# Quantisation by masks and diagonal matrices in place of a ladder of dependent steps, in the prologue of a four-layer kernel

## Chip, cores and metric

The kernel runs on one core of a Trainium2 chip, as one program in one launch. The metric is device time in microseconds; lower is better. The engines are TensorE (PE), VectorE (DVE), ScalarE (ACT), GpSimd (POOL) and SyncE (SP), which issues most of the DMAs.

## What is computed

Four residual layers on x of shape (8, 128, 512), in fp32:

```python
# layer 0
cb = codebook / jnp.clip(jnp.max(jnp.abs(codebook)), 1e-08)      # 8 levels
delta = lora_B @ lora_A * (LORA_ALPHA / LORA_RANK)                # rank 64
normalized = (weight + delta).reshape(O, I // GROUP, GROUP) / jnp.exp(scale_log)
thresholds = (cb[:-1] + cb[1:]) * 0.5
quantized = cb[jnp.searchsorted(thresholds, normalized, side='left')]
x = x + x @ ((quantized * scale).reshape(O, I) + delta).T
# layer 1: dense plus a low-rank adapter per batch entry
x = x + (x @ W1.T + bias + s[b] * (x @ a[b].T) @ b_[b].T)
# layer 2: attention, 32 query heads, 8 key heads, keys and values from a paged cache
# layer 3: x @ (W + b's mask of signs), with a coefficient per batch entry
```

The change touches only what happens before layer 2: how `quantized` is found, and the order of the work around it.

## The kernel before

Every fp32 product on TensorE is made of three fp32r products: each operand is split into a rounded part (names ending in H) and a rest (L). ScalarE makes the H with a copy that rounds, and the L is a subtraction, on VectorE or GpSimd.

The program has three blocks, each ending in a barrier of all engines: a prologue (`program`, L971 to L1432), the attention loop over 64 steps (`attention`, L91) and the last layer (`last_layer`, L639). Each engine executes its own list in the order in which it is written; semaphores join them.

The prologue folds layers 0 and 1 into matrices. The 512 x 512 weight stands as four tiles W[:, t, :] of 128 x 512.

- TensorE makes the low-rank part of each tile (pM, L1185); ScalarE copies it scaled to DL (L1073), VectorE adds it to W (`weigh`, L1308), ScalarE divides by the scale of each group of 128 (`normalise`, L1080), giving NR; tile 0 is divided on VectorE (L1312).
- The ladder finds the level. Of the seven thresholds (`edge`) the highest comes first: (NR > edge) * step (L1326). Then, six times, ScalarE adds the next step as a bias (`add_leaf`, L1090) and VectorE forms (NR > edge) * that (`cut_step`, L1330). After that one operation adds the lowest level and multiplies by the scale Z (L1333), and `sum_w` (L1339) adds DL, which has the identity on its diagonal. Two tiles are in flight at a time.
- ScalarE rounds W to WH (`round_w`, L1095), VectorE makes WL (`low_w`). The same is done to layer 1's weight: r_raw, RH, RL.
- TensorE multiplies: pM = R * W over the four tiles (L1194 to L1212), with the adapter's part pA between; from these come MH, ML, AH, AL.
- Then come the products with x, in two halves of 512 tokens (`half(hf)`): `x2_main(hf, o)` for four output blocks o, `low(hf)` for the adapter's low-rank rows into the one bank pL. VectorE multiplies these rows by the selected scaling (`low_rows`, L1407), ScalarE rounds them to loH, VectorE makes loL, and `x2_low(hf, o)` adds them to the block. ScalarE writes the blocks back to xTs (`x2_block`, L1144), and TensorE turns them into rows (`turn_rows`, L1249).
- Beside that run the angles of the rotary tables (`angle`, VectorE), sine on ScalarE (L1159, L1161), the tables themselves on GpSimd (`tables`, L1049), and the first nine chunks of attention weights: DMA by SP, rounding on ScalarE (`round_chunk`, L1108), rests on VectorE (`low_chunk`). SP also issues three sets of 16 page copies (`copy_pages`, L84), and the barrier waits for that issue.

PSUM has eight banks: four pM, pA, pL and two of p_rows (pT in the code), which the kernel before uses in `turn_rows` alone.

Of the kernel before, what the change touches and what calls it, by code (L numbers as in the profile page):

```python
# [5 lines left out]
FP32 = mybir.dt.float32  # L6
# [3 lines left out]
ALU = mybir.AluOpType  # L10
# [39 lines left out]
BANK = [0, 1, 0, 1, 0]  # L50

# [754 lines left out]
def program(nc, xT, seqlens, adapter, table, coeff, mask, codebook, w0, scale_log, loraA, loraBT,  # L806
# [26 lines left out]
    with outer:  # L833
# [22 lines left out]
        with prep:  # L856
# [15 lines left out]
            loH = sbuf(c, "loH", [P, HALF_TOKENS], F32R)  # L872
            loL = sbuf(c, "loL", [P, HALF_TOKENS], F32R)
# [9 lines left out]
            cbt = sbuf(c, "cbt", [P, 6, 8])  # L883
            sel = sbuf(c, "sel", [P, B])
# [15 lines left out]
            leaf = qB[:, :, :].rearrange("p b d -> p (b d)").rearrange("p (t i) -> p t i", t=2)  # L900
# [6 lines left out]
            lo_f = W[:, 0, :]  # L907
# [19 lines left out]
            (dv, pl, ident_ok, iota_ok, cuts_in, cuts_ok, inv_ok, pos_ok, delta_ok, scaled, summed, normed, lifted, one_ok,  # L927
             r_diag, r_hi, r_lo, ab_hi, ab_lo, x_hi, x_lo, stepped, leaf_ok, w_ok, w_hi, w_lo, m_done, m_hi, m_lo, a_done, a_hi, a_lo,
# [3 lines left out]
                "normed", "lifted", "one_ok", "r_diag", "r_hi", "r_lo", "ab_hi", "ab_lo", "x_hi", "x_lo", "stepped", "leaf_ok",  # L932
# [9 lines left out]
            step = cbt[:, 3, :]  # L942

# [59 lines left out]
            def _(pool):  # L1003
# [497 lines left out]
```

## Time and profile before

| | us |
|---|---|
| median of 3 runs | 1269.32 (1268.02 to 1269.87) |
| the profiled execution | 1268.86, span 1266.7 |
| PE busy | 1200.2 (95%) |
| DVE busy | 983.8 (78%) |
| POOL busy | 841.8 (66%) |
| ACT busy | 796.4 (63%) |

The span is the time between the first and last instruction of the profiled execution; 2.2 us lie around it. Busy shares are averages over stages with different limits. In the views, a row of the timeline gives the start, the duration, engine, line, operation, what is written and read, and in brackets how long the engine was idle before it and what ended that. A matmul's duration overlaps that of the next one, so the rate is read from starts. PEclk is the granted TensorE clock as a share of 2.4 GHz.

### The profile page before, as it was taken

To read this page: it belongs to the slowest core of one execution; us is meant where nothing else is said; L and a number is where in the kernel's file an instruction comes from. 1 tells how busy PE (TensorE), PEld (TensorE's weight loads), DVE (VectorE), ACT (ScalarE), POOL (GpSimd) and SP (SyncE) were. 2 spreads that over 40 slices of the span, in tenths; PEclk is the share of its full clock that TensorE was granted. 3 is DMA by queue.
4 is the path that set the end of the run, shared out by engine and by line. 5 is a ranking of instruction groups with operands and counts; after the bars stand their busy time and mean duration, and the time that the engine had idled before them with its cause. 6 is when DMAs were issued, how large, how long until landed. Compare 5 with 4: busy or idle time off the path is not lost. (4 is left out here: it accounts for less than half of the span.)

```text
span 1266.7 us, 30623 instructions
## 1 busy us (share of the span) xinstructions
PE 1200.2 (95%) x6872; PEld 1035.7 (82%) x6872; DVE 983.8 (78%) x2200; ACT 796.4 (63%) x1648; POOL 841.8 (66%) x1257
## 2 busy tenths in 40 slices
PE   2777899999999999999999999999999999999978
PEld 0566688888888888888888888888888888888757
DVE  6772688888888888888888888888888888888633
ACT  5544566666666666666666666666666666666544
POOL 2242777777777777777777777777777777777511
PEclk9988999999999999999999999999999999999999
DMA  5212333223333332333333223333332233332045
GB/s 174 76 55 59 81 85 77 74 79 84 85 85 84 84 82 67 83 84 84 84 85 84 70 75 84 84 85 84 85 84 68 79 83 85 84 84 55 1 148 192
DMA packets 234854, 106.60 MB, mean 84 GB/s; under 512 B 152657, under 2 KB 218450, under 8 KB 234706
## 3 DMA queue, kind: packets, MB, share of 16 engines
q1 hardware_dynamic: 233680, 106.20, 32.2%
q10 hardware_dynamic: 1154, 0.18, 0.1%
q8 instruction: 8, 0.13, 0.0%
q14 instruction: 12, 0.10, 0.0%
HBM read 104.20 MB, written 35.65 MB: 110 GB/s over the span
## 5 line engine op out<-in xcount | busy, mean ns | idle before, releaser
L342 ACT ACTIVATE prob<-scores,bias,q_inv 128x640 f32<-128x640 f32 x256 | 227.1, 887 | 297.9 <-DVE bias L437 297.9
L411 DVE TENSOR_TENSOR ptL<-turned,ptH 128x512 fp32r<-128x512 f32 x320 | 220.7, 690 | 104.4 <-ACT ptH L335 101.5
L431 DVE CUSTOM_DVE_ANT_0 scores<-scores,late 128x640 f32<-128x640 f32 x256 | 211.9, 828 | 42.7 <-PE scores L61 33.7
L259 POOL TENSOR_SCALAR prob<-prob,den_inv 128x640 f32<-128x640 f32 x256 | 206.2, 806 | 15.0 <-DVE den_inv L442 12.2
L335 ACT CAST ptH<-turned 128x512 fp32r<-128x512 f32 x320 | 179.3, 582 | 25.5 <-PE turned L537 25.5
L537 PE MATMUL turned<-ident,prob 128*128 128x128 f32 x1280 | 192.0, 272 | 0.0
L537 PEld LDWEIGHTS turned<-ident,prob 128*128 128x128 f32 x1280 | 159.9, 141 | 27.2 <-DVE ptL L411 0.6
L61 PE MATMUL p_q<-wH,xH 128*128 (+1 forms) x512 | 178.0, 348 | 2.8 <-DVE xL L411 2.3
L61 PE MATMUL scores<-kH,qH 128*128 128x320 f32 x512 | 170.8, 334 | 3.7 <-ACT prob L342 2.6
L61 PE MATMUL p_q<-wH,xL 128*128 (+1 forms) x512 | 173.0, 338 | 0.0
L61 PE MATMUL p_q<-wL,xH 128*128 (+1 forms) x512 | 172.7, 337 | 0.0
L61 PE MATMUL scores<-kL,qH 128*128 128x320 f32 x512 | 158.9, 310 | 0.0
L61 PE MATMUL scores<-kH,qL 128*128 128x320 f32 x512 | 158.4, 309 | 0.0
L61 PE MATMUL p_o<-ptH,vH 128*128 128x512 f32 x320 | 147.6, 461 | 2.4 <-DVE ptL L411 1.9
L61 PE MATMUL p_o<-ptL,vH 128*128 128x512 f32 x320 | 126.5, 395 | 0.0
L61 PE MATMUL p_o<-ptH,vL 128*128 128x512 f32 x320 | 126.3, 395 | 0.0
L306 POOL TENSOR_TENSOR q_u<-q_u,q_w 128x512 f32<-128x512 f32 x64 | 83.9, 1310 | 55.0 <-DVE q_u L480 55.0
L61 PEld LDWEIGHTS scores<-kH,qH 128*128 128x128 f32 x512 | 96.9, 189 | 22.1 <-issue 11.0
L312 POOL TENSOR_SCALAR q_mean<-q_sums 128x4 f32<-128x4 f32 x64 | 12.4, 194 | 148.8 <-DVE q_sums L497 148.8
L61 PEld LDWEIGHTS p_q<-wH,xH 128*128 128x128 f32 x512 | 97.3, 190 | 11.4 <-DVE xL L411 2.5
L61 PEld LDWEIGHTS p_q<-wL,xH 128*128 128x128 f32 x512 | 97.2, 190 | 10.5
L61 PEld LDWEIGHTS p_q<-wH,xL 128*128 128x128 f32 x512 | 97.3, 190 | 7.9
(211 smaller groups left out, 2888.3 us busy)
## 6 DMA issues: line engine op xcount, KB each, us to landing
gathered<-in_kv_cache SPq DMA_DIRECT2D x1024, 32.0 KB, 2.1
wr<-in_wall SPq DMA_DIRECT2D x64, 320.0 KB, 3.3
k_raw<-gathered SPq DMA_DIRECT2D x64, 256.0 KB, 3.6
v_raw<-gathered SPq DMA_DIRECT2D x64, 256.0 KB, 4.1
raw_mask<-in_mask SPq DMA_DIRECT2D x8, 1024.0 KB, 5.6
xTs<-in_xT SPq DMA_DIRECT2D x2, 1024.0 KB, 11.1
out<-y SPq DMA_DIRECT2D x8, 256.0 KB, 2.1
r_raw<-in_wall SPq DMA_DIRECT2D x5, 320.0 KB, 3.1
```

Source lines behind the costliest of these rows:

```text
L61: return nc.tensor.matmul(o, l, r, start=start, stop=stop)
L259: done = Gp.tensor_scalar(prob[p][:, h, :], prob[p][:, h, :], den_inv[p][:, h:h + 1], 1.0, ALU.mult, ALU.mult)
L306: Gp.tensor_tensor(q_u[:, :, :], q_u[:, :, :], q_w[:, :, :], ALU.add).then_inc(q_ready, 1)
L312: Gp.tensor_scalar(q_mean[:, :], q_sums[:, :], 1.0, P * EPS, ALU.mult, ALU.add).then_inc(q_mean_ok, 1)
L335: A.copy(ptH[j % 3][:, :], turned[BANK[j]][:, :]).then_inc(pt_hi, 1)
L342: A.activation(prob[p][:, h, :].rearrange("p (a k) -> p a k", a=2), scores[h % 2][:, :, 0:HALF], ACT.Exp, bias=bias[p][:, h:h + 1], scale= ...
L411: return V.tensor_tensor(o, full, high.bitcast(FP32), ALU.subtract)
L431: V.tensor_tensor_reduce(out=s, in0=s, in1=late[:, :, :], scale=1.0, scalar=LOWEST, op0=ALU.subtract, op1=ALU.max, accum_out=row_max[:, h: ...
L537: last = nc.tensor.transpose(turned[BANK[j]][:, h * P:(h + 1) * P], prob[buffer][:, h, j * P:(j + 1) * P], ident[:, :])
```

## The change

Thresholds and steps stay the same. The level of a tile is now the sum over j of (NR > edge j) * step j, made by TensorE.

- VectorE makes the masks (NR > edge j), 0 or 1, for j = 0 to 3 and GpSimd those for j = 4 to 6, into spare parts of wH (even tiles) and wL (odd tiles).
- ScalarE makes seven diagonal tiles 128 x 128 that carry the steps, rounded; GpSimd seven that carry their rests. VectorE supplies the rests by two small operations ahead of the scale's exponential.
- TensorE adds up in a p_rows bank: 14 matmuls a tile (`codes`), 56 in all, between the low-rank products and the products R * W. VectorE decodes from PSUM (`decode`) and sums.
- The masks of tile t overwrite those of tile t - 2 and wait for `coded`; `codes(t)` overwrites the bank of tile t - 2 and waits for `decoded`.
- ScalarE's 24 biased additions go. The rests of x move from GpSimd to VectorE. VectorE's small index operations move from the ladder's gaps to behind the x rests. The first half of x is rounded between WH of tile 0 and WH of tile 1.
- `low(1)` moves ahead of `x2_low(0, 0)`; the two halves have lo_f, loH and loL of their own (in DL, RH and RL). On VectorE `low_rows(1)` moves from behind six chunk rests to between the two angles; on ScalarE `low_row(1)` moves likewise, and the two sines move ahead of `round_chunk(1)`.

Core of the diff:

```diff
+                for j in range(CUTS):
+                    Gp.tensor_scalar(diags[1][:, j, :], ident[:, :], step_rest[:, j:j + 1], 1.0, ALU.mult, ALU.mult
+                                     ).then_inc(diag_lo, 1)
...
+                    for j in range(CUTS_DVE, CUTS):
+                        Gp.tensor_scalar(masks[t % 2][:, j, :], NR[:, t, :], edge[:, j:j + 1], 1.0, ALU.is_gt, ALU.mult
+                                         ).then_inc(mask_pool, 1)
+
+                cut_masks(0)
+                cut_masks(1)
                 pool.wait_ge(in_r, 16)
...
-                pool.wait_ge(w_lo, C)
-                for hf in range(2):
-                    pool.wait_ge(x_hi, hf + 1)
-                    Gp.tensor_tensor(xL[:, :, half(hf)], xTs[:, :, half(hf)], xH[:, :, half(hf)].bitcast(FP32),
-                                     ALU.subtract).then_inc(x_lo, 1)
+                diagonal(0)
+                diagonal(1)
+                cut_masks(2)
+                diagonal(2)
+                cut_masks(3)
+                diagonal(3)
...
+                for j in range(CUTS):
+                    A.activation(diags[0][:, j, :], ident[:, :], ACT.Identity, scale=step[:, j:j + 1]).then_inc(diag_hi, 1)
...
                 low_row(0)
                 round_chunk(0)
-                round_chunk(1)
+                low_row(1)
                 x2_block(0, 0)
-                round_chunk(2)
-                round_chunk(3)
-                x2_block(0, 1)
                 act.wait_ge(trig_in, 1)
...
                 A.activation(trig[:, 1, :], trig[:, 1, :], ACT.Sin).then_inc(trig_out, 1)
+                round_chunk(1)
+                round_chunk(2)
+                x2_block(0, 1)
+                round_chunk(3)
                 x2_block(0, 2)
...
+                def codes(t):
+                    if t == 0:
+                        pe.wait_ge(diag_hi, CUTS)
+                        pe.wait_ge(diag_lo, CUTS)
+                    wait(pe, decoded, t - 1)
+                    for j in range(CUTS):
+                        if j < CUTS_DVE:
+                            pe.wait_ge(mask_dve, t * CUTS_DVE + j + 1)
+                        else:
+                            pe.wait_ge(mask_pool, t * (CUTS - CUTS_DVE) + j - CUTS_DVE + 1)
+                        matmul(nc, pT[t % 2][:, :], diags[0][:, j, :], masks[t % 2][:, j, :], j == 0, False)
+                        last = matmul(nc, pT[t % 2][:, :], diags[1][:, j, :], masks[t % 2][:, j, :], False, j == CUTS - 1)
+                    last.then_inc(coded, 1)
...
                 x2_main(0, 1)
+                low(1)
                 x2_low(0, 0)
...
-                low(1)
                 x2(1, 0)
...
+                def cut_masks(t):
+                    dve.wait_ge(normed, t + 1)
+                    if t >= 2:
+                        dve.wait_ge(coded, t - 1)
+                    for j in range(CUTS_DVE):
+                        V.tensor_scalar(masks[t % 2][:, j, :], NR[:, t, :], edge[:, j:j + 1], None, ALU.is_gt
+                                        ).then_inc(mask_dve, 1)
+
+                def decode(t):
+                    dve.wait_ge(coded, t + 1)
+                    V.scalar_tensor_tensor(grouped(W[:, t, :]), grouped(pT[t % 2][:, :]), cbt[:, 1, 0:1], per_group(Z, t),
+                                           ALU.add, ALU.mult).then_inc(decoded, 1)
+                    dve.wait_ge(decoded, t + 1)
                     dve.wait_ge(one_ok, t + 1)
...
+                cut_masks(2)
+                decode(0)
+                low_r(0)
+                cut_masks(3)
+                low_w(0)
+                decode(1)
+                for t in range(1, C):
+                    low_r(t)
+                decode(2)
+                low_w(1)
+                decode(3)
+                low_w(2)
+                low_w(3)
...
                 angle(0, 0.0, 0.0)
+                low_rows(1)
                 angle(1, 0.25, float(np.float32(np.pi / 2)))
                 for m in range(6):
                     low_chunk(m)
-                low_rows(1)
```

TensorE from its first instruction, before (kA holds the low-rank factors, pM the four banks of the low-rank parts and then of the products):

```order
L61 MATMUL pM0<-kA 128x512 [waits in_lora]
L61 MATMUL pM1<-kA 128x512
L61 MATMUL pM2<-kA 128x512
L61 MATMUL pM3<-kA 128x512
L61 MATMUL pM0<-RH,WH 128x512 [waits r_lo,r_hi,w_lo,summed,scaled]
L61 MATMUL pM0<-RH,WL 128x512
L61 MATMUL pM0<-RL,WH 128x512
```

and now (wH and wL hold masks and diagonals here):

```order
L63 MATMUL pM0<-kA 128x512 [waits in_lora]
L63 MATMUL pM1<-kA 128x512
L63 MATMUL pM2<-kA 128x512
L63 MATMUL pM3<-kA 128x512
L63 MATMUL p_rows0<-wH 128x512 [waits mask_dve,diag_lo,diag_hi]
L63 MATMUL p_rows0<-wH,wL 128x512
L63 MATMUL p_rows0<-wH 128x512 [waits mask_dve]
L63 MATMUL p_rows0<-wH,wL 128x512
```

Fifty-six such matmuls now stand between the low-rank products and the products R * W, which come behind the last of them with the same waits as before.

VectorE in the middle of the quantisation, before (qA holds the ladder's value, acc holds NR and DL, qB ScalarE's additions):

```order
L1330 SCALAR_TENSOR_TENSOR qA<-acc,cbt,qB 128x512 [waits lifted] x4
L1333 SCALAR_TENSOR_TENSOR qA<-qA,cbt,ex 128x512 [waits stepped]
L1330 SCALAR_TENSOR_TENSOR qA<-acc,cbt,qB 128x512 [waits lifted]
L1339 TENSOR_TENSOR W<-qA,acc 128x512 [waits one_ok,stepped]
L1330 SCALAR_TENSOR_TENSOR qA<-acc,cbt,qB 128x512 [waits lifted]
L1326 TENSOR_SCALAR qA<-acc,cbt 128x512 [waits w_ok,normed]
L1277 TENSOR_TENSOR WL<-W,WH 128x512 [waits w_hi]
L1277 TENSOR_TENSOR RL<-r_raw,RH 128x512 [waits r_hi]
L1330 SCALAR_TENSOR_TENSOR qA<-acc,cbt,qB 128x512 [waits lifted] x2
```

and now, from the masks of tile 2 to the decoding of tile 1:

```order
L1354 TENSOR_SCALAR wH<-acc,cbt 128x512 [waits coded,normed]
L1354 TENSOR_SCALAR wH<-acc,cbt 128x512 x3
L1359 SCALAR_TENSOR_TENSOR W<-p_rows0,cbt,ex 128x512 [waits coded]
L1363 TENSOR_TENSOR W<-W,acc 128x512 [waits one_ok,decoded]
L1301 TENSOR_TENSOR RL<-r_raw,RH 128x512 [waits r_hi]
L1354 TENSOR_SCALAR wL<-acc,cbt 128x512 [waits coded,normed]
L1354 TENSOR_SCALAR wL<-acc,cbt 128x512 x3
L1301 TENSOR_TENSOR WL<-W,WH 128x512 [waits w_hi]
L1359 SCALAR_TENSOR_TENSOR W<-p_rows1,cbt,ex 128x512 [waits coded]
L1363 TENSOR_TENSOR W<-W,acc 128x512 [waits one_ok,decoded]
```

The waits for ScalarE (lifted) between single steps have become waits for TensorE (coded) once a tile, and `decode` of tile 1 stands behind the masks of tile 3.

VectorE after the first half's low-rank rows, before (trig holds the angles):

```order
L1393 SCALAR_TENSOR_TENSOR trig<-qA,trig 128x512 [waits dv] x2
L1395 TENSOR_SCALAR trig<-trig 128x512 [waits dv]
L1396 TENSOR_SCALAR trig<-trig 128x512 [waits dv]
L1277 TENSOR_TENSOR wL<-wr0,wH 128x640 [waits c_hi]
L1277 TENSOR_TENSOR wL<-r_raw,wH 128x640 [waits c_hi] x3
L1277 TENSOR_TENSOR wL<-W,wH 128x640 [waits c_hi] x2
L1407 TENSOR_TENSOR W<-pL,sel 128x512 [waits low_lo,low_done]
L1277 TENSOR_TENSOR loL<-W,loH 128x512 [waits low_hi]
```

and now:

```order
L1419 SCALAR_TENSOR_TENSOR trig<-qA,trig 128x512 [waits dv] x2
L1422 TENSOR_SCALAR trig<-trig 128x512 [waits dv]
L1432 TENSOR_TENSOR acc<-pL,sel 128x512 [waits low_done]
L1301 TENSOR_TENSOR RL<-acc,RH 128x512 [waits low_hi]
L1415 TENSOR_SCALAR qA<-qA 128x512
L1416 TENSOR_SCALAR qA<-qA 128x512 [waits dv]
L1417 TENSOR_SCALAR qA<-qA 128x512 [waits dv]
```

The second half's low-rank rows (L1407, now L1432) have moved from behind the second angle and six chunk rests to between the angles.

## Rows read from the trace of the kernel before

**Rows 1.** Windows: stretch, length, then busy us and count of PE, PEld, DVE, ACT, POOL, PEclk, DMA.
```profile
39.30:61.70 22.40, 20.90 (x96) 17.63 (x96) 16.54 (x30) 13.90 (x19) 6.22 (x2) 0.92 0.33 104
61.70:83.80 22.10, 22.08 (x98) 17.95 (x97) 15.77 (x24) 9.94 (x15) 7.33 (x4) 1.00 0.19 57
83.80:90.20 6.40, 0.00 (x0) 0.00 (x0) 5.71 (x5) 1.25 (x2) 6.40 (x5) 0.69 0.18 58
90.20:110.20 20.00, 18.10 (x80) 14.60 (x80) 4.31 (x8) 8.10 (x14) 2.99 (x2) 0.84 0.06 15
110.20:1220.00 1109.80, 1092.00 (x6408) 950.86 (x6408) 898.30 (x2048) 720.12 (x1539) 801.13 (x1215) 1.00 0.31 78
```

**Rows 2.** Timeline of DVE, 14 to 55 us: start, duration, engine, line, operation.
```profile
14.05 0.54 DVE L1326 TENSOR_SCALAR qA<-acc,cbt 128x512 f32<-128x512 f32 x1
...
26.09 1.41 DVE L1330 SCALAR_TENSOR_TENSOR qA<-acc,cbt,qB 128x512 f32<-128x512 f32 x2 [0.33 <-ACT qB L1090]
...
28.96 0.68 DVE L1339 TENSOR_TENSOR W<-qA,acc 128x512 f32<-128x512 f32 x1
...
38.42 0.69 DVE L1277 TENSOR_TENSOR RL<-r_raw,RH 128x512 fp32r<-128x512 f32 x1
...
53.95 0.68 DVE L1277 TENSOR_TENSOR WL<-W,WH 128x512 fp32r<-128x512 f32 x1
```

**Rows 3.** Timeline of PE, 8 to 91 us.
```profile
8.90 7.19 PE L61 MATMUL pM<-kA 64*128 64x512 f32 x8 [8.90 <-DMA kA<-in_loraBT]
39.36 0.76 PE L61 MATMUL pM<-RH,WH 128*128 128x512 f32 x1 [23.27 <-DVE RL L1277]
...
40.78 0.63 PE L61 MATMUL pM<-RH,WH 128*128 128x512 f32 x1
41.20 0.63 PE L61 MATMUL pM<-RH,WL 128*128 128x512 f32 x1
...
45.04 0.51 PE L61 MATMUL pM<-RH,WL 128*128 128x512 f32 x1
...
54.69 0.50 PE L61 MATMUL pM<-RH,WH 128*128 128x512 f32 x1 [1.44 <-DVE WL L1277]
...
61.76 0.44 PE L61 MATMUL pM<-wH,MH 128*128 128x512 f32 x1
...
90.30 0.80 PE L61 MATMUL pM<-loH,bH 128*128 128x512 f32 x1 [6.52 <-DVE loL L1277]
```

**Rows 4.** Windows of PE alone: stretch, length, PE busy and count, PEclk, DMA.
```profile
55.30:58.70 3.40, 3.40 (x10) 0.53 0.60 201
```

**Rows 5.** DVE's groups by form, 0 to 110 us: count, busy, mean ns, idle before.
```profile
L1330 DVE SCALAR_TENSOR_TENSOR qA<-acc,cbt,qB 128x512 f32<-128x512 f32 x24 | 17.5, 750 | 4.7 <-ACT qB L1090 4.5
...
L1391 DVE TENSOR_SCALAR qA<-qA 128x512 f32<-128x512 f32 x2 | 0.9, 428 | 0.1
```

**Rows 6.** Tile vH from 110 us on: shortest, median, longest ns.
```profile
L250 POOL TENSOR_SCALAR vH<-v_raw x64: 618/622/628, 124.8 to 1190.4; 128x512 fp32r<-128x512 f32 x64
```

**Rows 7.** Timeline of DVE, 78 to 88 us.
```profile
78.53 0.82 DVE L1277 TENSOR_TENSOR wL<-wr,wH 128x640 fp32r<-128x640 f32 x1
...
83.67 3.68 DVE L1277 TENSOR_TENSOR wL<-W,wH 128x640 fp32r<-128x640 f32 x2
87.27 0.68 DVE L1407 TENSOR_TENSOR W<-pL,sel 128x512 f32<-128x512 f32 x1
```

**Rows 8.** Timeline of ACT, 78 to 81 us.
```profile
78.65 0.63 ACT L1161 ACTIVATE trig<-trig 128x512 f32<-128x512 f32 x1 [3.28 <-DVE trig L1396]
...
79.75 1.34 ACT L1108 CAST wH<-W 128x640 fp32r<-128x640 f32 x2
```

**Rows 9.** Timeline of POOL, first and last of the eight table products.
```profile
79.41 3.65 POOL L1049 TENSOR_TENSOR qA<-trig,nwq 128x512 f32<-128x512 f32 x2 [14.77 <-issue]
...
91.34 1.85 POOL L1049 TENSOR_TENSOR kB<-trig,nwk 128x512 f32<-128x512 f32 x1
```

**Rows 10.** Timeline of SP's queue: the third set of page copies.
```profile
83.49 11.77 SPq L84 DMA_DIRECT2D gathered<-in_kv_cache  x16
```

More of the change, by code:

```diff
@@ L906, in program @@
             b_raw = ab_space[:, D:2 * D]
-            lo_f = W[:, 0, :]
+            lo_f = [W[:, 0, :], DL[:, 0, :]]
+            masks = [w[:, 0:CUTS * D].rearrange("p (j i) -> p j i", j=CUTS) for w in (wH, wL)]
+            diags = [w[:, CUTS * D:CUTS * (D + P)].rearrange("p (j i) -> p j i", j=CUTS) for w in (wH, wL)]
             spare = slice(REGION + CHUNK, REGION + CHUNK + C * B * P)
@@ L1138, in low_row @@
                     act.wait_ge(low_f, hf + 1)
-                    wait(act, x2_done, hf * C)
-                    A.copy(loH[:, :], lo_f).then_inc(low_hi, 1)
+                    A.copy(loH[hf][:, :], lo_f[hf]).then_inc(low_hi, 1)
                 def x2_block(hf, o):
@@ L1192, in adapter @@
                     return last
+                def codes(t):
[11 more added lines that the diff above has]
+                    last.then_inc(coded, 1)
+                for t in range(C):
+                    codes(t)
                 for t in range(C):
@@ L1336, in sum_w, with low_r, low_x @@
-                def sum_w(t):
-                    dve.wait_ge(stepped, stepped_by(t, LEAVES + 1))
-                    dve.wait_ge(one_ok, t + 1)
-                    V.tensor_tensor(W[:, t, :], bare[:, t % 2, :], DL[:, t, :], ALU.add).then_inc(w_ok, 1)
+                def low_r(t):
+                    dve.wait_ge(r_hi, t + 1)
+                    rest(RL[:, t, :], r_raw[:, t, :], RH[:, t, :]).then_inc(r_lo, 1)
+                def low_x(hf):
+                    dve.wait_ge(x_hi, hf + 1)
+                    rest(xL[:, :, half(hf)], xTs[:, :, half(hf)], xH[:, :, half(hf)]).then_inc(x_lo, 1)
@@ new lines, in cut_masks @@
+                def cut_masks(t):
+                    dve.wait_ge(normed, t + 1)
+                    if t >= 2:
+                        dve.wait_ge(coded, t - 1)
[7 more added lines that the diff above has]
+                    dve.wait_ge(decoded, t + 1)
+                    dve.wait_ge(one_ok, t + 1)
+                    V.tensor_tensor(W[:, t, :], W[:, t, :], DL[:, t, :], ALU.add).then_inc(w_ok, 1)
@@ L1341, in _ @@
+                weigh(0)
+                dve.wait_ge(summed, 1)
+                V.tensor_tensor(grouped(NR[:, 0, :]), grouped(W[:, 0, :]), per_group(IV, 0), ALU.mult).then_inc(normed, 1)
+                weigh(1)
                 dve.wait_ge(cuts_ok, 1)
-                cut_step(0, 0)
+                cut_masks(0)
                 weigh(2)
+                cut_masks(1)
+                weigh(3)
                 dve.wait_ge(in_pages, 16)
@@ L1410, in low_rows @@
                     dve.wait_ge(low_hi, hf + 1)
-                    rest(loL[:, :], lo_f, loH[:, :]).then_inc(low_lo, 1)
+                    rest(loL[hf][:, :], lo_f[hf], loH[hf][:, :]).then_inc(low_lo, 1)
                 def low_chunk(m):
```

136 lines of the change are left out of this document (47 added, 89 removed).

## Prediction, made before the changed kernel was run

> **What bounds the kernel now.** I read the windows first. From 110.2 us on, TensorE is busy 1092 of 1109.8 us in the attention loop and the last layer [rows 1], whose code the change leaves alone; that stretch should come back as it was. The other 110 us are the prologue. It ends at a barrier of all engines, so what counts is when its last engine is done, and each microsecond off its longest chain is one off the span.
>
> The prologue has three places where TensorE isn't working at its full rate. First, it finishes the four low-rank products at 8.90 + 7.19 = 16.1 us and then waits 23.27 us for RL (VectorE, L1277) [rows 3]. In that hole VectorE and ScalarE climb the quantisation ladder: per tile, six dependent steps of 0.75 us on VectorE, each behind a ScalarE addition, then decoding and sum [rows 2, 5]. The ladder's last tile is ready at 53.95 us [rows 2]. Second, it has a hole of 6.52 us at 90.30 for loL [rows 3]: `low_rows(1)` stands behind six chunk subtractions in VectorE's order and begins at 87.27 [rows 7]. Third, the clock. Equal matmuls start 0.42 us apart at 40.78 and 41.20 (1.2 GHz) and last 0.63 us; the one at 45.04 is the first shorter one, 0.51 [rows 3]: 5.7 us at the low level after the long idle time. A hole of 1.44 us before 54.69 was followed by 3.4 us at a granted clock of 0.53 [rows 3, 4]; after the hole before 90.30 the clock is low for some 6 us (0.84 on average over 20 us) [rows 1, 3]. At the high level (2.4 GHz) the work goes at 22.1 / 98 = 0.2255 us a matmul [rows 1]; I use 0.2275, the spacing that 96 of them give over 61.76 to 83.6.
>
> I call T the moment at which the products with x begin: 61.76 now [rows 3]. After T come 48.4 us up to 110.2.
>
> **The change up to T.** It removes 24 ladder steps of 0.75 us, their 24 ScalarE additions and four first steps of 0.54 [rows 2, 5]. It adds 28 masks (16 on VectorE, 12 on GpSimd), seven diagonal tiles on each of ScalarE and GpSimd, two small VectorE operations, and 56 TensorE matmuls in front of the products.
>
> The small operations (steps rounded and their rest) push the chain of VectorE back by about 0.5 us. ScalarE's seven diagonals and its table load end near 11.9, so the first low-rank copy is late by 0.9; both meet at about 12.5. NR of tile 0 is ready at 14.0, as before, when the first ladder step began at 14.05 [rows 2]. None of this is on the path, since TensorE is with its low-rank products until 16.1; it is cover as long as the diagonals and first masks are there by then.
>
> A mask is one VectorE operation with one column operand and no second operation. The nearest row is the old first step, 0.54 with two column operands; with constants alone it is 0.43; with two inputs 0.75 [rows 2, 5]. I take 0.49, bounds 0.43 and 0.75. A GpSimd mask is near the rounding of 128x512, 0.622 us [rows 6]. Four and three a tile are 2.0 and 1.9 us, side by side. A bound from above is mutual hindrance: VectorE's subtraction of 128x640 takes 0.82 us alone and 3.68 / 2 = 1.84 while GpSimd multiplies [rows 7], and GpSimd's own go at 1.84 to 1.85 meanwhile [rows 9]. If masks only take turns, a tile costs 4 x 0.49 + 3 x 0.62 = 3.8 us.
>
> Here the Trainium skill bears on the change: SBUF — State Buffer, section "Who interferes with whom", says that a VectorE scalar operation in its two-port form and a GpSimd operation hold the same port pair exclusively, one blocking the other. By that rule the masks take turns; the widened subtractions fit it, but no row here shows a VectorE scalar operation beside GpSimd. I take turns as likelier and keep side by side as the other end.
>
> Now the chain, first side by side. TensorE starts codes(0) at 16.1. At 0.427 us a matmul a tile takes 14 x 0.427 = 6.0 us, more than its masks. With the 5.7 us seen at 39.36, the clock rises at 21.8; codes(0) ends at 22.0 and codes(1), 14 x 0.2275 = 3.2 us, at 25.2. Masks of tile 2 must wait for coded(0), as they overwrite tile 0's: 22.1 to 24.0 on both engines. codes(2) also waits for decode(0) to have read its PSUM bank (24.0 + 0.75): it runs 25.2 to 28.4. VectorE goes on: sum of tile 0 (0.68 [rows 2]) to 25.5, RL(0) to 26.1, masks of tile 3 to 28.0, WL(0) to 28.6, decode(1) to 29.4. So codes(3) starts at 29.4, with a new hole of 1.0 us on TensorE, and ends at 32.6. VectorE meanwhile ends sum 1 at 30.0, RL(1 to 3) at 31.9, decode and sum of tile 2 at 33.3, WL(1) at 34.0, tile 3 at 35.4, WL(2) and WL(3) at 36.7, aL and bL at 37.9. It then makes the x rests that GpSimd made, some 2.3 us each, and half are done at 40.1, far ahead of T; behind them the small index work ends at 45.0, when it must start ML(0).
>
> The products start at 32.65 at the high level. Each of four tiles is 12 x 0.2275 = 2.7 us and its adapter part 16.3 / 4 - 2.7 = 1.35 us. All 96 are 16.3 us, and no wait (WL(1) 34.0, bL 37.9, WL(3) 36.7) comes late by its place. T = 49.0. If masks take turns, VectorE's masks of tiles 2 and 3 and GpSimd's r_raw additions in between shift decode(1) by 1.5 us and with it codes(3): T = 50.5. I take 50.5, which is 11.3 us earlier than 61.76. The x rests of 9 us on GpSimd were hidden and bring nothing.
>
> **After T.** TensorE: x2_main(0,0), low(0), x2_main(0,1), now low(1), and so on; the same 96 matmuls up to x2_main(1,0), ending at T + 21.9. VectorE's low_rows(1) now comes after angle(0), about T + 12.5 to T + 14.5, so the 6.5 us hole closes, and so does the half clock behind it: 6 us at half rate give 3.0 back. But angle(1) is later by the 2.1 us of low_rows(1); it ends at T + 18.9 against T + 16.9 now (78.65 - 61.76) [rows 8]. ScalarE takes its sine first, then, in its new order, five chunk roundings (1.34 for two [rows 8], about 0.63 apart) and three evictions of 0.6: the eviction of block (0,3) is done at T + 24.6. TensorE wants it for turn_rows(0) at T + 22.5: a new hole of 2.1 us. Whether the clock falls after it can't be read from here (it did after 1.44 us); I add half of the 1.7 us of a fall, 0.8. The tail saves 6.5 + 3.0 - 2.1 - 0.8 = 6.6.
>
> Who else could be last? GpSimd's tables took 79.41 to 93.2, 13.8 us [rows 9]; from T + 19.5 they end at T + 33.3. VectorE's nine chunk rests at up to 1.88 end near T + 35. SP issues its third set of page copies (11.77 us [rows 10]) once three rests are done, near T + 24: it ends near T + 37. TensorE and its last row copies end at T + 41.7. SP is earlier in everything ahead, as RL is done at 32 instead of 39.
>
> **Sum.** 11.3 + 6.6 = 17.9 us. The profiled execution took 1268.86 us (span 1266.7), the median of three is 1269.32, 0.04% apart. 1268.86 - 17.9 = 1251.0 us.
>
> Good ends: side by side (1.5), clock up after 3.4 instead of 5.7 us (1.2), no fall in the tail (0.8) give 1247.5. Poor ends: masks of 0.75 on VectorE (16 x 0.26, of which some half is on the path: 2), a clock that falls in the hole before codes(3) (1.7) give 1254.7. This forecast's own range is 1247 to 1255; chance 0.82.
>
> **Rivals.** (a) The codes don't raise the clock. The low-rank products, also 7 us without a hole, stay at the low level: 7.19 / 8 = 0.9 us for 512 columns. Against it: they are fp32 with 64 rows, the codes have the type and shape of the products that did raise it. Then 56 x 0.427 = 23.9, codes end at 40.0, products lose another 2.8, T = 59.1; gain 2.7 + 6.7: 1259.5. Chance 0.09. (b) The tail's gain goes to another engine: page copies or chunk rests, hindered for longer, end after TensorE by up to 3 us: 1254. The margin of SP is only some 4 us. Chance 0.05. (c) Slower: VectorE's masks starve TensorE. Place: cut_masks beside GpSimd's. Price: m a mask instead of 0.49. VectorE's chain is then 14.7 + 16 m + 5.6 up to codes(3), TensorE stays at the low level, T = 45.4 + 16 m. At 1.84, the worst of the rows, T = 74.8 and the time is 1268.86 + 13.0 - 6.7 = 1275. It makes a loss from m = 1.45 us. Against it: turns cost less, and GpSimd has only three operations to interleave. Chance 0.02 slower, and 0.02 near 1.45, which would be no change.
>
> **How the numbers follow.** Predicted is the likeliest case, 1251. For 8 in 10, the range takes that case and (b) and leaves out (a), (c): 1247 to 1257. 0.2% is 2.5 us, about what a measurement here can tell from nothing; only (c) comes near it: faster 0.96, same 0.02, slower 0.02.
>
> **What would show it.** In the trace after: codes from 16.1 without a hole, 0.427 us apart (512 columns at 1.2 GHz), then 0.2275 from about 22; codes(3) behind a hole of 1 to 2.5 us for decode(1); products from 32.6 to 34; x2_main(0,0) at 49 to 50.5; no hole for loL; a hole of about 2 us before turn_rows(0) for ScalarE's xTs; barrier near 92. Masks of 0.49 us on VectorE beside 0.62 on GpSimd refute turns; longer ones, both at once, speak for them. A start of the products at 40 is rival (a). If the loop's part isn't 1110 us within 1.5, something outside this working decided.

## The result, and the profile after

| | before | after |
|---|---|---|
| median of five runs, us | 1269.32 (1268.02 to 1270.19) | 1262.05 (1260.43 to 1264.17) |
| ratio | | 0.9945, interval 0.9934 to 0.9957 |
| profiled execution, its span | 1268.86, 1266.7 | 1261.99, 1260.2 |
| products with x begin (T) | 61.76 | 62.53 |
| from T to ScalarE's first step behind the barrier | 48.65 | 40.92 |

The kernel is faster by 7.3 us. The forecast was 17.9 us, 1251.0, with a range of 1247 to 1257: the sign is right, the time lies outside the range. The two last rows of the table say where it went. The part after T gained 7.7 us, 1.1 more than forecast. The part up to T, which was to gain 11.3, lost 0.8.

Windows of the kernel after, in the columns of [rows 1]: the first two are the quantisation, then the products R * W, the part after T in two pieces, and the rest of the kernel.

```profile
14.00:33.00 19.00, 13.01 (x39) 8.00 (x37) 14.38 (x26) 8.71 (x20) 18.44 (x13) 1.00 0.43 159
33.00:46.18 13.18, 8.86 (x20) 5.52 (x21) 6.64 (x10) 2.87 (x5) 12.97 (x8) 0.61 0.28 90
46.18:62.53 16.35, 16.35 (x97) 14.31 (x96) 12.97 (x23) 4.78 (x6) 0.00 (x0) 1.00 0.27 77
62.53:86.97 24.44, 22.72 (x102) 18.46 (x101) 16.88 (x25) 10.52 (x17) 4.79 (x3) 1.00 0.13 39
86.97:103.17 16.20, 14.47 (x77) 11.71 (x77) 10.77 (x10) 8.54 (x15) 9.29 (x6) 1.00 0.19 53
103.17:1213.00 1109.83, 1091.98 (x6404) 951.77 (x6404) 895.26 (x2048) 719.38 (x1539) 800.13 (x1215) 0.99 0.31 78
```

The last row covers as long a stretch as the last of [rows 1], and TensorE's work in it is the same: busy 1091.98 us with 6404 matmuls, against 1092.00 with 6408. From ScalarE's first step behind the barrier to the end of the span it is 1156.8 us (103.45 to 1260.2), before 1156.3 (110.41 to 1266.7). So the attention loop and the last layer took almost no part: 0.5 us. The fifth number of busy time is GpSimd's. It works 18.44 of 19.00 us and 12.97 of 13.18 us, while TensorE works 13.01 and 8.86. Before the products GpSimd is now the engine without a pause. In the second window TensorE's granted clock is 0.61.

GpSimd's timeline of the kernel after:

```profile
14.56 6.49 POOL L1039 TENSOR_SCALAR wH<-acc,cbt 128x512 fp32r<-128x512 f32 x3 [1.23 <-DVE acc L1367]
21.02 6.44 POOL L1039 TENSOR_SCALAR wL<-acc,cbt 128x512 fp32r<-128x512 f32 x3
27.44 1.72 POOL L1046 TENSOR_TENSOR r_raw<-r_raw,ident 128x128 f32<-128x128 f32 x4
...
29.97 8.43 POOL L1039 TENSOR_SCALAR wH<-acc,cbt 128x512 fp32r<-128x512 f32 x3
...
38.80 6.75 POOL L1039 TENSOR_SCALAR wL<-acc,cbt 128x512 fp32r<-128x512 f32 x3
```

L1039 is the mask. Three of them take 6.4 to 8.4 us: the twelve take 28.1 us, where the forecast had 12 x 0.62 = 7.4. From 14.56 to 45.55 GpSimd never waits, so its own length sets the end. (One such mask with little else going on takes 2.05 us, as the probe below shows: 12 x 2.05 is 24.6 of the 28.1.)

The masks by tile, in the columns of [rows 6], first those in wH (VectorE's, then GpSimd's), then GpSimd's in wL:

```profile
L1354 DVE TENSOR_SCALAR wH<-acc,cbt x8: 468/542/903, 14.9 to 23.6; 128x512 fp32r<-128x512 f32 x8
...
L1039 POOL TENSOR_SCALAR wH<-acc,cbt x6: 2149/2416/3182, 14.6 to 35.8; 128x512 fp32r<-128x512 f32 x6
```

```profile
L1039 POOL TENSOR_SCALAR wL<-acc,cbt x6: 1993/2076/2800, 21.0 to 43.5; 128x512 fp32r<-128x512 f32 x6
```

VectorE's mask has a median of 0.54 us (forecast 0.49), GpSimd's of 2.42 and 2.08. The same comparison costs about four times as much on GpSimd.

TensorE's timeline of the kernel after; in brackets the idle time and what ended it:

```profile
15.88 0.79 PE L63 MATMUL p_rows<-wH 128*128 128x512 f32 x1
...
19.46 0.49 PE L63 MATMUL p_rows<-wH 128*128 128x512 f32 x1
...
25.55 0.50 PE L63 MATMUL p_rows<-wL,wH 128*128 128x512 f32 x1 [1.40 <-POOL wL L1039]
...
33.20 0.73 PE L63 MATMUL p_rows<-wH 128*128 128x512 f32 x1 [3.12 <-POOL wH L1039]
...
45.60 0.50 PE L63 MATMUL p_rows<-wL,wH 128*128 128x512 f32 x1 [1.24 <-POOL wL L1039]
...
46.18 0.40 PE L63 MATMUL pM<-RH,WH 128*128 128x512 f32 x1
...
62.53 0.45 PE L63 MATMUL pM<-wH,MH 128*128 128x512 f32 x1
...
86.97 1.09 PE L1273 MATMUL p_rows<-ident,xTs 128*128 128x128 f32 x8 [1.72 <-ACT xTs L1152]
```

The one hole of 23.27 us [rows 3] is gone; seven small ones stand in its place, each ended by a mask of GpSimd's. The waits put them together (sum in us, number, longest):

```profile
PE p_rows L63 <- POOL wH L1039: 6.4, 4, 3.1
PE p_rows L63 <- POOL wL L1039: 3.9, 3, 1.4
```

That is 10.3 us. The clock had risen at 19.46 and fell in the hole of 3.12 us; from 33.20 to 43.31 matmuls that follow each other directly start 0.43 us apart again. So the products that began at 39.36 [rows 3] begin at 46.18. They run without a hole at the high level and end 16.35 us later, which takes the 6.8 us back but for 0.8.

VectorE's timeline of the kernel after shows the same from the other side:

```profile
22.02 2.44 DVE L1354 TENSOR_SCALAR wH<-acc,cbt 128x512 fp32r<-128x512 f32 x4
24.38 0.74 DVE L1359 SCALAR_TENSOR_TENSOR W<-p_rows,cbt,ex 128x512 f32<-128x512 f32 x1
29.68 0.87 DVE L1363 TENSOR_TENSOR W<-W,acc 128x512 f32<-128x512 f32 x1 [4.55 <-POOL acc L1032]
```

The sum of tile 0 waits 4.55 us for the identity on DL's diagonal: `diagonal(0)` stands behind GpSimd's masks of tiles 0 and 1 and its additions to r_raw. Behind this sum stand RL(0) and the masks of tile 3. I had counted the queue behind VectorE's waits, not the one behind GpSimd's masks.

Behind T the rows answer to [rows 7 to 10]. VectorE's `low_rows(1)`, and ScalarE's second sine and first step behind the barrier, in the kernel after:

```profile
74.95 0.68 DVE L1432 TENSOR_TENSOR acc<-pL,sel 128x512 f32<-128x512 f32 x1
...
81.42 0.63 ACT L1166 ACTIVATE trig<-trig 128x512 f32<-128x512 f32 x1 [2.59 <-DVE trig L1422]
...
103.45 0.62 ACT L327 CAST xH<-xTs 128x512 fp32r<-128x512 f32 x1 [0.28 <-PEq L858]
```

That first step in the kernel before:

```profile
110.41 0.62 ACT L325 CAST xH<-xTs 128x512 fp32r<-128x512 f32 x1 [0.28 <-PEq L856]
```

`low_rows(1)` starts at T + 12.4, where the forecast had it. The sine starts at T + 18.9, as forecast. There is no hole for loL any more, and one of 1.72 us before the turned rows (row 86.97 above; forecast about 2).

### The profile page after: what moved, and what is told of

Its sections match the earlier page's. It is cut to its first block and busy times, and to the rows that moved or that the text cites. A ratio compares the mean times of both kernels' runs of the same rounds, so it can differ in the third digit from the quotient of the medians.

```text
span 1260.2 us, 30737 instructions
## 1 busy us (share of the span) xinstructions
PE 1214.6 (96%) x6928; PEld 1045.6 (83%) x6928; DVE 979.9 (78%) x2192; ACT 782.6 (62%) x1631; POOL 861.8 (68%) x1274
## 5 line engine op out<-in xcount | busy, mean ns | idle before, releaser
L433 DVE CUSTOM_DVE_ANT_0 scores<-scores,late 128x640 f32<-128x640 f32 x256 | 211.8, 827 | 45.8 <-PE scores L63 36.8
L314 POOL TENSOR_SCALAR q_mean<-q_sums 128x4 f32<-128x4 f32 x64 | 12.4, 194 | 146.5 <-DVE q_sums L499 146.5
L63 PEld LDWEIGHTS p_q<-wL,xH 128*128 128x128 f32 x512 | 97.7, 191 | 10.5
```

The costliest lines, as they stand in the source:

```text
L63: return nc.tensor.matmul(o, l, r, start=start, stop=stop)
L314: Gp.tensor_scalar(q_mean[:, :], q_sums[:, :], 1.0, P * EPS, ALU.mult, ALU.add).then_inc(q_mean_ok, 1)
L433: V.tensor_tensor_reduce(out=s, in0=s, in1=late[:, :, :], scale=1.0, scalar=LOWEST, op0=ALU.subtract, op1=ALU.max, accum_out=row_max[:, h: ...
```

## Experiments

Two questions: is GpSimd's mask alone to blame, and is its price the operation or its neighbours? Times are medians, each beside runs of the kernel before on the same chip.

| run | median us | kernel before | ratio and interval |
|---|---|---|---|
| gps_mult | 1251.47 | 1268.37 | 0.9853 (0.9834 to 0.9873) |
| d7 | 1252.58 | 1268.37 | 0.9870 (0.9853 to 0.9887) |
| d6 | 1251.08 | 1268.37 | 0.9859 (0.9842 to 0.9875) |
| tail_only | 1262.77 | 1268.37 | 0.9953 (0.9938 to 0.9967) |
| d6_rl | 1255.74 | 1268.85 | 0.9894 (0.9878 to 0.9911) |
| d7_rl | 1253.42 | 1268.85 | 0.9878 (0.9862 to 0.9895) |
| d6_rl_evict | 1252.51 | 1268.85 | 0.9863 (0.9847 to 0.9879) |
| d6_ev | 1250.99 | 1268.45 | 0.9859 (0.9844 to 0.9874) |
| d6_evict | 1249.78 | 1268.45 | 0.9847 (0.9834 to 0.9861) |

### Another operation in the same instruction (gps_mult)

```diff
-  Gp.tensor_scalar(..., edge[:, j:j + 1], 1.0, ALU.is_gt, ALU.mult)
+  Gp.tensor_scalar(..., edge[:, j:j + 1], 1.0, ALU.mult, ALU.mult)
```

A multiplication gives no mask, so this kernel doesn't compute the quantisation; it is for the time alone.

> The changed kernel with the comparison of the 12 GpSimd masks replaced by a multiplication of the same operands; this leaves the quantisation wrong and everything else as it is. Theory A (the comparison itself is what is slow on GpSimd: its masks took 2.0 to 3.2 us against 0.62 for a multiplication of the same size): the 12 operations fall to 0.6 to 1.0 us, the TensorE holes for them go, the products with x start at 50 to 51.5 us instead of 62.5, time 1250 to 1252 us. Theory B (GpSimd is slowed by VectorE's masks, whatever it computes): they stay near 2 us, time 1262. Theory C (the column operand or the rounded output is slow there): also 2 us, 1262.

Tile wH of this run, GpSimd's line:

```profile
L1039 POOL TENSOR_SCALAR wH<-acc,cbt x6: 690/858/2248, 14.5 to 25.4; 128x512 fp32r<-128x512 f32 x6
```

TensorE's timeline, the one hole above 0.2 us that is left before the products, and T:

```profile
30.93 0.80 PE L63 MATMUL p_rows<-wL,wH 128*128 128x512 f32 x1 [2.52 <-DVE W L1359]
...
52.05 0.45 PE L63 MATMUL pM<-wH,MH 128*128 128x512 f32 x1
```

Same place, same tiles, same counts, and the median falls from 2.42 to 0.86 us; the twelve take 12.6 us instead of 28.1. So it is the operation that is dear on GpSimd, and not the port, the rounded output or the neighbours. Which operations are dear, the probes below show.

T is 52.05, and the time 1251.47 lies 0.5 from the forecast. Two misses of opposite sign meet in that figure: T is 1.55 later than the 50.5 of the forecast, and the part after T is 1.1 shorter, as in the kernel after. The hole for decode(1) isn't the miss. TensorE starts behind it at 30.93, and the forecast with turns had 29.4 + 1.5 = 30.9. The clock fell in it: the first matmul behind it lasts 0.80 us, as the one at 15.88 above, which ran at the low level, and not 0.50, as the one at 25.55. With that codes(3) takes 4.8 us (30.93 to 35.74) instead of the 3.2 of the forecast, and that is the whole 1.55.

Beside these cheap operations the two engines do take turns. GpSimd's three and VectorE's four instructions for tile 2 in gps_mult:

```profile
22.53 4.54 POOL L1039 TENSOR_SCALAR wH<-acc,cbt 128x512 fp32r<-128x512 f32 x3
```

```profile
22.56 1.66 DVE L1354 TENSOR_SCALAR wH<-acc,cbt 128x512 fp32r<-128x512 f32 x4
```

VectorE's four masks go by at the pace that they have alone, and GpSimd's first multiplication, begun 0.03 us ahead of them, lasts 2.25 us, where the shortest takes 0.69. In tiles 0 and 3 it is VectorE that is held up: its four masks take 3.12 and 3.10 us.

### Fewer masks on GpSimd (d7, d6)

```diff
-CUTS_DVE = 4
+CUTS_DVE = 7
```

The diff is that of d7; d6 has a 6 there.

> The changed kernel with all seven masks of a tile on VectorE, none on GpSimd. If the 12 GpSimd masks are what keeps the quantisation long (A, B or C), VectorE's chain sets it: 28 masks of 0.47 us without hindrance, codes(3) ends near 36.7 us, products with x start near 53 us, time about 1252.6 us (1251.5 to 1254). If something else holds TensorE there (the decoding, the clock), the start stays near 60 and the time near 1260.

> The changed kernel with six masks of a tile on VectorE and one on GpSimd. Theory A: one GpSimd mask of 2.1 to 2.8 us a tile fits beside six of 0.5 to 0.6; the products with x start near 52 to 53 us, time 1251.5 to 1253, the same as with seven or up to 1 us less. Theory B (hindrance grows with what VectorE does): GpSimd's masks become longer than 3 us, start near 56, 1256.

Tile wH of d6:

```profile
L1039 POOL TENSOR_SCALAR wH<-acc,cbt x2: 2184/2202/2221, 14.5 to 22.6; 128x512 fp32r<-128x512 f32 x2
```

TensorE's timeline of d6:

```profile
27.95 0.52 PE L63 MATMUL p_rows<-wH 128*128 128x512 f32 x1 [2.76 <-DVE W L1359]
...
52.58 0.45 PE L63 MATMUL pM<-wH,MH 128*128 128x512 f32 x1
```

One digit in the code brings T from 62.53 to 52.58 and wins 10 us more than the change did. d7 came out as expected (T 52.66, 1252.58 us); its interval and d6's overlap, so one mask a tile on GpSimd isn't shown to be better than none. A GpSimd mask is still 2.2 us when there is only one a tile, so their number doesn't set their price. The holes for GpSimd are gone; the one left waits for decode(0), which stands behind VectorE's masks of tile 2.

### The part after T alone (tail_only)

The kernel before, with its ladder, and of the change only this:

```diff
                 x2_main(0, 1)
+                low(1)
                 x2_low(0, 0)
...
                 angle(0, 0.0, 0.0)
+                low_rows(1)
                 angle(1, 0.25, float(np.float32(np.pi / 2)))
```

with the second lo_f, loH and loL and ScalarE's new order.

> The kernel before with only the second half of the change: the low-rank rows of both halves ahead, with buffers of their own, and the order of ScalarE and VectorE that belongs to them; the ladder stays. My theory (the ladder's replacement moved the start of the products from 61.8 to 62.5 us and so brought nothing or lost 0.8; all of the gain is from here): 1269.3 - 7.7 = 1261.6 us, a hole of 1.5 to 2.2 us before the first turned rows in place of 6.5. Rival (the tail gains only because page copies and chunks came earlier with the new quantisation): above 1264.

TensorE's timeline of this run:

```profile
60.12 0.47 PE L61 MATMUL pM<-wH,MH 128*128 128x512 f32 x1
...
84.54 1.09 PE L1248 MATMUL p_rows<-ident,xTs 128*128 128x128 f32 x8 [1.71 <-ACT xTs L1143]
```

Its interval and that of the whole change cover each other, and from T to ScalarE's first step behind the barrier it takes 40.87 us (60.12 to 100.99), as the whole change does (40.92). So the gain of the change is that of the moved low-rank rows, with ScalarE's order that belongs to them; the new quantisation as written brought nothing that these runs can tell from zero. T is 60.12 here, with the same code ahead of it as before: the products start 0.12 us earlier, the clock rises at 43.2 instead of 45.0, and no clock falls behind the hole at 54.55. So T has a play of some 1.6 us that no instruction of the program sets, and the 0.8 us by which it moved in the change lies within it.

### GpSimd's price by operation (probe, probe2)

Both are d7 with additional GpSimd instructions on 128x512, in a stretch where GpSimd has nothing to do; their results aren't used. Each form stands twice, the last of each run once.

```diff
+  for i in range(2):
+      do(Gp.tensor_scalar(scr[:, i, :], src, e, 1.0, ALU.is_gt, ALU.mult))
...
+  pool.wait_ge(probe_ok, 1)
```

> The kernel with all masks on VectorE (d7), with 13 extra GpSimd operations on 128x512 fp32 in its idle time before the tables, while VectorE does little: twice each of (x > column) * 1, (x > 0.5) * 1, x * column * 1, (x - column) * constant, min(max(x, 0), 1), (x >= column) * 1, and once (x > column) + 0. Their results are not used. Theory A (the comparison is slow on GpSimd, alone and with any operand): the comparisons take 2.0 to 2.2 us, multiplication and subtraction 0.6 to 0.7, and max/min shows whether the order relations as such are slow (2 us) or only the comparisons (0.7). Theory C (a column operand is what costs): (x > 0.5) at 0.7 and x * column at 2. Time as d7, 1252.6, since GpSimd is idle there for 30 us.

> As probe, with other GpSimd operations on 128x512 fp32 in the same idle time: twice each of a tensor minus a broadcast column (two-tensor form), x * 2 + 0.5, (x + 0.5) * 2, x * 2 alone, x > column alone, and once (x * 2) > 0.5. In probe only x * column * 1 was fast (0.74 us); comparison, subtraction and max/min took 2.0 to 2.2. Theory D (only a pair of multiplications has the fast form): x * 2 + 0.5 and (x + 0.5) * 2 take 2 us. Theory E (the comparison, the order relations and subtraction are slow, addition is not): these two take 0.7. A single operation: 0.7 for the multiplication; for the comparison alone 2 us if the first operation sets it, 0.7 if it was the pairing.

GpSimd's timeline of probe, two of each: mask; two multiplications; subtraction, then multiplication; maximum, then minimum.

```profile
45.46 4.11 POOL L1059 TENSOR_SCALAR qB<-acc,cbt 128x512 f32<-128x512 f32 x2 [20.50 <-DVE wL L1320]
...
53.69 1.49 POOL L1063 TENSOR_SCALAR qB<-acc,cbt 128x512 f32<-128x512 f32 x2
55.28 4.11 POOL L1065 TENSOR_SCALAR qB<-acc,cbt 128x512 f32<-128x512 f32 x2
59.47 4.00 POOL L1067 TENSOR_SCALAR qB<-acc 128x512 f32<-128x512 f32 x2
```

GpSimd's timeline of probe2: x - broadcast column as a tensor_tensor; x * 2 + 0.5; (x + 0.5) * 2; x * 2 with no second operation; x > column with no second operation.

```profile
45.07 2.16 POOL L1059 TENSOR_TENSOR qB<-acc,cbt 128x512 f32<-128x512 f32 x2 [18.68 <-DVE wL L1318]
47.33 1.35 POOL L1061 TENSOR_SCALAR qB<-acc 128x512 f32<-128x512 f32 x2
48.76 1.36 POOL L1063 TENSOR_SCALAR qB<-acc 128x512 f32<-128x512 f32 x2
50.21 3.09 POOL L1065 TENSOR_SCALAR qB<-acc 128x512 f32<-128x512 f32 x2
53.40 3.24 POOL L1067 TENSOR_SCALAR qB<-acc,cbt 128x512 f32<-128x512 f32 x2
```

A pair of multiplication and multiplication or addition costs 0.68 to 0.75 us; every pair tried that has a comparison, a subtraction or a maximum in it costs 1.9 to 2.2. A constant for the column changes next to nothing (3.94 for two masks at 49.65, L1061 of probe). I had expected the subtraction at the low price and missed. I had also held that a comparison is dear and the rest cheap; the multiplication alone, at 1.55, says that this is not the rule. Why some forms are cheap was not found.

Each of the two was timed once: 1256.02 us (probe) and 1252.14 (probe2), with 1252.6 expected for probe. In probe the additional instructions weren't free: TensorE's hole before the turned rows is 2.89 us instead of 1.71, and the eight turns behind it take 1.97 us instead of 1.09. The lengths above are those of GpSimd's own instructions.

### Order on VectorE, and rests beside masks (d6_rl, d7_rl)

The hole for decode(0) goes if decode comes ahead of the masks of the tile after next. Both runs do that, and move layer 1's rests, RL, to GpSimd. With it GpSimd's additions of the identity come earlier, ScalarE's last division comes behind the roundings of layer 1's weight, and VectorE's page indices come behind decode of tile 3; these weren't run alone.

```diff
-                cut_masks(2)
                 decode(0)
-                low_r(0)
-                cut_masks(3)
+                cut_masks(2)
                 low_w(0)
                 decode(1)
-                for t in range(1, C):
-                    low_r(t)
+                cut_masks(3)
                 decode(2)
...
+                    Gp.tensor_tensor(RL[:, t, :], r_raw[:, t, :], RH[:, t, :].bitcast(FP32), ALU.subtract)
```

> Six masks on VectorE and one on GpSimd, decoding of tile t - 2 ahead of the masks of tile t, the rests of layer 1's weight on GpSimd instead of VectorE, page indices later. In the trace of d6 VectorE has no idle time from 14 to 46 us and TensorE a hole of 2.8 us for decode(0). If VectorE's chain is what sets the start of the products now: 4 us less work ahead of it and no hole; codes(3) ends near 32.5 us with hindrance between the two engines, start of the products with x 49 to 50.5 instead of 52.6, time 1248.5 to 1249.5. If hindrance eats it (GpSimd's subtractions of two tiles slow VectorE's masks to 0.7 us and more): start 51.5 or later, 1250 to 1251.

> As d6_rl, but with all seven masks on VectorE. VectorE has 2 us more to do and GpSimd 8.6 us less, so GpSimd's rests come earlier. Start of the products with x 50 to 51.5, time 1249.5 to 1250.5, some 1 us above d6_rl. If taking turns is dear, it is as fast as d6_rl or faster.

VectorE's and GpSimd's timelines of d6_rl:

```profile
29.77 5.80 DVE L1358 TENSOR_SCALAR wL<-acc,cbt 128x512 fp32r<-128x512 f32 x6
```

```profile
22.45 1.30 POOL L1052 TENSOR_TENSOR RL<-r_raw,RH 128x512 fp32r<-128x512 f32 x1
...
30.22 4.28 POOL L1052 TENSOR_TENSOR RL<-r_raw,RH 128x512 fp32r<-128x512 f32 x3
```

VectorE's timeline of d7_rl, seven masks beside three rests and seven with GpSimd idle:

```profile
25.23 5.93 DVE L1358 TENSOR_SCALAR wH<-acc,cbt 128x512 fp32r<-128x512 f32 x7
...
33.07 2.86 DVE L1358 TENSOR_SCALAR wL<-acc,cbt 128x512 fp32r<-128x512 f32 x7
```

Neither was faster than d6. d6_rl was slower, with intervals that don't touch; d7_rl's overlaps those of d6 and d7, though T is 53.69 in it against 52.66 in d7. Seven masks alone take 2.86 us; beside three rests 5.93, that is 1.0 us more for each rest, though a rest keeps nearly its own length (1.43 against 1.30 for the one at 22.45, with no mask beside it). Of the 4.6 us between the spans of d6_rl and d6 only 1.9 lie ahead of the barrier (ScalarE's first step behind it at 95.38 against 93.49); from there to the end of the span the same code took 1158.1 us against 1155.4, and why wasn't found. The VectorE time that the rests were to free came back as waiting, and TensorE got holes for single masks (d6_rl: 1.56, 0.63, 0.68 and 0.69 us in tile 3).

### ScalarE's evictions ahead of the roundings (d6_rl_evict, d6_ev, d6_evict)

```diff
-                round_chunk(2)
                 x2_block(0, 1)
-                round_chunk(3)
                 x2_block(0, 2)
+                x2_block(0, 3)
+                round_chunk(2)
+                round_chunk(3)
                 round_chunk(4)
                 round_chunk(5)
-                x2_block(0, 3)
```

d6_ev is d6 with that; d6_evict has decode ahead of the masks as well, with RL on VectorE behind the masks of tile 3, GpSimd's additions of the identity earlier and the page indices later; d6_rl_evict is d6_rl with that.

> As d6_rl, with the evictions of blocks 1 to 3 of the first half ahead of four chunk roundings on ScalarE. The hole of 1.7 us before the first turned rows (seen in the changed kernel, tail_only, d6 and gps_mult alike) should go, since the eviction is ready 2 us earlier. If nothing else takes its place: 1.7 us less than d6_rl, about 1247.3. Rival: the chunks, rounded later, push VectorE's rests and SP's third set of page copies to the end of the prologue, and the gain is below 0.7 us.

> The kernel with six masks on VectorE and one on GpSimd (d6) plus, on ScalarE, the evictions of blocks 1 to 3 of the first half ahead of four chunk roundings. In d6_rl_evict this took the hole of 1.7 us before the first turned rows away and shortened the stretch from the first product with x to the barrier from 40.6 to 38.7 us, while the start of the products differed. Theory (the two parts are independent): start of the products near 52.6 as in d6, stretch 38.8, time 1251.1 - 1.8 = 1249.3 us. Rival (SP's third set of page copies or VectorE's last rests end the prologue now): above 1250.5.

> As d6_ev, with decode of tile t - 2 ahead of the masks of tile t on VectorE, and layer 1's rests still on VectorE, behind all masks. In d6 TensorE waits 2.8 us for decode(0), and its clock falls after it. Theory (that hole only shifts work on an engine, VectorE, that has no idle time before 38 us, so closing it is worth what VectorE is freed of and no more): the start of the products moves by less than 1.5 us from 52.6, time 1248 to 1249.3. Rival (the hole and the low clock behind it are on the path): start near 50, 1246.5.

In all three the hole before the turned rows is gone and the part from T to the barrier is 2 us shorter, as expected: in d6_ev T is 53.08 and ScalarE's first step behind the barrier stands at 92.09, 39.0 us on, against 40.9 in d6 (52.58 to 93.49). Against d6_rl that is 3.2 us less in time (1252.51), of which the stretch explains 1.9. T, however, was 1.3 us later in the profiled execution (55.84 against 54.50), and what is left of the 3.2 lies behind the barrier. The 1247.3 that I had expected rested on a d6_rl that didn't come true. Against d6 it is nothing (1250.99, 1251.08, expected 1249.3), though the step stands 1.4 us earlier. The rival of that expectation, page copies or VectorE's rests that end the prologue, didn't come either, as the step stands earlier. In d6 1155.4 us pass from that step to the end of the span, and in d6_ev 1157.6, with the same code. TensorE's window of the last stretch of d6, and then that of d6_ev; the columns are length, busy time and count, granted clock, DMA:

```profile
1180.00:1248.00 68.00, 56.48 (x266) 0.99 0.47 159
```

```profile
1180.00:1248.00 68.00, 58.98 (x264) 0.95 0.47 155
```

Two matmuls fewer need 2.5 us more of busy time, at a clock of 0.95 instead of 0.99. In these two profiled executions part of what was won ahead was given back at the clock; that this is the cause of the equal medians I only argue. In tail_only, too, 1157.6 us pass from the step to the end of the span, against 1156.3 before, and no run here holds the clock fixed.

TensorE's holes of d6_evict before T:

```profile
24.98 0.47 PE L63 MATMUL p_rows<-wH 128*128 128x512 f32 x1 [1.21 <-DVE wH L1354]
...
30.18 0.47 PE L63 MATMUL p_rows<-wL,wH 128*128 128x512 f32 x1 [1.17 <-DVE wL L1354]
...
35.37 0.47 PE L63 MATMUL pM<-RH,WH 128*128 128x512 f32 x1 [1.77 <-DVE RL L1301]
```

One hole of 3.7 us in d6_ev (27.87) became three of 1.2 to 1.8, with no fall of the clock behind any (1.00 from 25 to 35 us); T is 52.07, within the 1.5 us of d6's that I had expected. At 1249.78 us d6_evict is the fastest version here, 1.5% below the kernel before and, by intervals that are far apart, faster than the change as made. Its interval and d6's cover each other, so its last steps aren't shown to pay.

## The prediction, point by point

**The loop doesn't change.** Right within the 1.5 us that the prediction allowed: 1156.8 us from behind the barrier to the end, against 1156.3.

**Start of the codes, and rival (a).** Codes start at 15.88 (forecast 16.1), 0.43 us apart, and the clock rises at 19.46, not 21.8. Rival (a), that the codes don't raise it, is refuted.

**VectorE's mask, 0.49.** Alone 0.41 us for each, beside GpSimd's masks 0.54 to 0.61 (four in 2.14 to 2.44 us). The forecast's 0.49 lies between. Not the error.

**GpSimd's mask: the step that failed.** "A GpSimd mask is near the rounding of 128x512, 0.622 us." It took 2.0 to 3.2. The row was the right instruction (tensor_scalar), shape and engine, with another pair of operations, two multiplications; gps_mult and the probes show that the pair sets the price. The bound from above, 1.84 from a VectorE subtraction and GpSimd products in each other's way, was below the truth. Nor did it enter a sum: the poor end of the range counts dearer masks on VectorE alone. Twelve masks at 1.84 are 22 us, and with GpSimd's additions (3.5) its chain from 14.5 ends at 40, T at about 57. With the 6.6 us of the tail that is 1257.5: the bound, run through the queue, would have moved the top of the range by half a microsecond, and the measured time lies another 4.5 above it. So the row was the wrong one, and not only used too little.

**What it cost.** The products start at 46.18 instead of 32.65. Of these 13.5 us, holes make 9.3 more than the 1.0 that I had. Fifteen matmuls at the low level between 33.2 and 43.3 make 15 x 0.2 = 3.0. Around each of the seven holes some 0.3 us goes that isn't in the hole itself (the matmul ahead of it runs to its end with none overlapping it, and the next start behind it comes 0.34 to 0.59 us on, not 0.23 or 0.43), 2.0 in all, and the earlier rise of the clock gave 1.1 back: 13.2 of 13.5. Against the 50.5 that I took, T is 12.0 late: gps_mult takes 10.5 of that back, and the fall of the clock in the hole for decode(1), which the forecast had only at its poor end, is the other 1.5.

**Turns.** I took turns as likelier, from VectorE's widened subtractions. It depends on the partner. Beside multiplications on GpSimd it is so, and decode(1) came as late as the forecast had it with turns (30.14 to 30.9 in gps_mult). Beside a rest on GpSimd it is so too: about 1.0 us more on VectorE for each rest of 1.43 (d6_rl, d7_rl). The Trainium skill, SBUF — State Buffer, section "Who interferes with whom", has a VectorE scalar operation in its two-port form and a GpSimd operation block each other; these two runs agree, with 5.93 us for seven masks against 2.86, though no trace tells which form the masks have. Beside GpSimd's masks it was not so: four VectorE masks took 2.14 to 2.44 us while GpSimd's single mask of 2.1 to 2.4 ran, and the longest was 0.90. Blocking for the whole of a GpSimd instruction would have made the longest some 2 us. The measurement decides here: these masks hinder each other by some tenths of a microsecond.

**After T.** Forecast 41.7 from T to the barrier, 6.6 us saved; measured 7.7. The hole for loL closed, the second sine stands at T + 18.9, the new hole before the turned rows is 1.72 (I had 2.1), and no clock fell behind it (granted 1.00 from 86.97 on), which gives back my 0.8. The third page copies end at T + 36.8, GpSimd's tables at T + 33.7; rival (b) didn't come.

**Rival (c).** Its mechanism happened, on the wrong engine. I priced VectorE's masks as the ones that starve TensorE and named 1.45 us as the point from which the change loses. GpSimd's have that role, three a tile instead of four, at 2.3 us on average: T moved by +0.8 us, less than the play of 1.6 us, so the quantisation half stands just on its own point of no gain, and the tail made the whole a gain.

## To carry to other kernels

An instruction's price on GpSimd comes from a row with the same operations in it, not only the same instruction, shape and type; where no row has them, the bound is to be run through the engine's whole queue, not added once. When work is split between two engines, count both queues to their end: here three of seven masks on the slower engine cost all that the new method had won, and one of seven, or none, gave it back. What one trace shows as won ahead of a stretch that doesn't change is to be timed in repeated runs: here that stretch lasted between 1155.4 us (d6) and 1158.1 (d6_rl) with the same code, and 1.4 us won ahead of it (d6_ev) didn't show in the median.

## What the runs showed of the hardware

- GpSimd, 128x512, fp32 in: multiplication with multiplication 0.74 us, with addition before or behind it 0.68; a pair with a comparison, a subtraction or a maximum 1.9 to 2.2; one operation alone 1.55 (multiplication) and 1.62 (comparison). Subtracting a broadcast column as a tensor_tensor costs 1.08, half of the same subtraction by a tensor_scalar.
- One operation alone on GpSimd is more than twice as slow as two multiplications in one instruction. Unexplained.
- A GpSimd rest (tensor_tensor) holds up a VectorE mask by about 1.0 us and loses 0.13 itself; GpSimd's dear masks hold up VectorE's by at most 0.4 (0.90 for the longest, 0.47 for the shortest). Beside GpSimd's cheap multiplications one side waits for the other: 2.25 us for a multiplication of 0.69, or 3.1 for four masks of 1.66.
- Products at the same place, behind the same code, ended 1.6 us apart in two executions (61.76 and 60.12), as the clock rose at 45.0 in one and at 43.2 in the other, and fell behind a hole of 1.44 us in the one and not behind one of 1.41 in the other. Single profiles differ by that much here without any cause in the program.
